# Attention's norm in a fused four-layer kernel: gamma and beta moved off GpSimd, VectorE's order changed, and a transpose of the first mixture issued later

### What is the reference?

```python
h = concatenate([tok(x), txt(x_txt)], axis=1)
# attention over m = layernorm(h)
mn = (m - mu) * rsqrt(var + EPS) * gamma + beta          # [N, L, 64]
q, k, v = mn @ Wq, mn @ Wk, mn @ Wv
g = sigmoid(mn @ Wg + bg)
att = softmax(einsum('slhc,tlhc->sth', q, k) * scale, axis=1)   # over 4 batches
h = h + (einsum('sth,tlhc->slhc', att, v) * g) @ Wo + bo
# mixture 1: 8 experts, the best two of each token
combine = top-2 weights of softmax(m @ router_w.T)
h = h + m + sum_e combine[:, e] * (gelu(m @ w1[e] + b1[e]) @ w2[e] + b2[e])
```

### Which lines change?

The norm of attention now writes only the centred tokens times the inverse deviation, straight into the buffer that TensorE reads, with a column of ones behind them. Gamma and beta enter twice: in the finished gram matrix (gamma by rows and by columns, and the terms with beta from the column sums that the ones give), and in ScalarE's copy of the transposed tokens, where a channel is a partition. That copy goes to `sig`, a second copy makes `ztH` from it. GpSimd keeps only the power. VectorE runs the statistics three groups ahead and behind the variance; ScalarE squares behind its copies. In the first mixture `turn_comb` moves behind the outputs and the spread of unit 7.

```diff
@@ attention, TensorE
-                       z[0:rows_, t, 2 * m:2 * m + 2, :] ..., z[0:rows_, t, :, :]      # 256 columns
+                mm = pe.matmul(ps[:, m, 0:B * D + 1], z[0:rows_, t, P * m:P * m + P], z[0:rows_, t, :],
...
+            pe.wait_ge(S("za_ready"), NG)
+            pe.wait_ge(S("diag_ready"), 1)
+            pe.matmul(ps[:, 2, 0:256], betB, tdiag, start=True, stop=True).then_inc(S("cross_mm"), 1)
@@ mix1_pe, step
+                    if u >= LAG:
+                        outputs(g, par, u - LAG)
+                    elif late(g, 1):
+                        outputs(g - 1, 1 - par, U + u - LAG)
+                    spread(g, par, u)
                     if u == 7 and ahead is not None:
                         ...
                         turn_comb(pe, "m", ahead)
-                    if u >= LAG:
-                        outputs(g, par, u - LAG)
-                    elif late(g, 1):
-                        outputs(g - 1, 1 - par, U + u - LAG)
-                    spread(g, par, u)
@@ attn_v
-                v.tensor_tensor(ztL[:, g], ps[:, 2 + 2 * par:4 + 2 * par, 0:TW], ztH[:, g].bitcast(F32), ALU.subtract)
+                v.tensor_tensor(ztL[:, g], sig[:, par], ztH[:, g].bitcast(F32), ALU.subtract)
...
                 if ahead is not None:
-                    if late(g, 1):
-                        v.wait_ge(S("z1_ready"), g)
                     ln_norm(v, "a", ahead, 1 - par)
                 if far is not None:
-                    ln_stats(v, "a", far, par)
-                if far is not None:
                     var(far, par)
+                if g + 3 < NG:
+                    ln_stats(v, "a", g + 3, 1 - par)
                 low(g, par)
...
             v.wait_ge(S("gram_mm"), NG)
-            v.tensor_copy(gramS[:, :, :], ps[:, 0:2, 0:256]).then_inc(S("gram_out"), 1)
+            link(v.tensor_scalar(tsum[:, 0:2], ps[:, 0:2, B * D], gcol, None, ALU.mult))
+            for m in range(2):
+                ins = v.tensor_scalar(tdiag[:, m, :], ident[:, :], tsum[:, m:m + 1], None, ALU.mult)
+            ins.then_inc(S("diag_ready"), 1)
+            link(v.tensor_scalar(tsum[:, 4:6], tsum[:, 0:2], tsum[:, 2:3], None, ALU.add))
+            for m in range(2):
+                ins = v.scalar_tensor_tensor(gS[:, m], ps[:, m, 0:B * D]..., gcol, gam..., ALU.mult, ALU.mult)
+            link(ins)
+            for m in range(2):
+                ins = v.scalar_tensor_tensor(gS[:, m], bet..., tsum[:, 4 + m:5 + m], gS[:, m], ALU.mult, ALU.add)
+            link(ins)
+            v.wait_ge(S("cross_mm"), 1)
+            v.tensor_tensor(gramS[:, :, :], gramS[:, :, :], ps[:, 2, 0:256]..., ALU.add).then_inc(S("gram_out"), 1)
@@ attn_s
-                s.activation(ztH[:, g], ps[:, 2 + 2 * par:4 + 2 * par, 0:TG * P], ACT.Copy).then_inc(S("z1h_ready"), 1)
+                s.activation(sig[:, par], ps[:, 2 + 2 * par:4 + 2 * par, 0:TW], ACT.Identity, bias=aff[:, 1:2], scale=aff[:, 0:1]).then_inc(S("za_ready"), 1)
+                s.wait_ge(S("za_ready"), g + 1)
+                s.activation(ztH[:, g], sig[:, par], ACT.Copy).then_inc(S("z1h_ready"), 1)
@@ attn_p
-                link(p.tensor_tensor(z3, four(zz[:, par]), row(gam), ALU.mult))
-                p.tensor_tensor(z3, z3, row(bet), ALU.add).then_inc(S("z1_ready"), 1)
...
+            for g in range(NG):
+                ln_pool(p, "a", g, g % 2)
@@ SyncE
+                for n, src in enumerate(("gamma", "beta")):
+                    sp.dma_start(aff[64 * h:64 * h + 64, n:n + 1], A["L0_attn_" + src]...).then_inc(S("row_in"), 16)
```

More of the change, by code:

```diff
@@ L79, in build @@
         bo_col = sb("bo_col", [P, 1])
+        aff = sb("aff", [P, 3])
         lgb = sb("lgb", [P, 2 * E])
@@ L159, in build @@
         with attn:
-            zs1 = sb("zs1", [P, 2, GW], F32, attn)
+            zs1 = sb("zs1", [P, 2, TG * (B * D + 1)], F32, attn)
+            tsum = sb("tsum", [P, 6], F32, attn)
+            tdiag = sb("tdiag", [P, 2, P], F32, attn)
+            betB = sb("betB", [P, 2, D], F32, attn)
             ztL = sb("ztL", [P, NG, 2, TW], F32R, attn)
@@ L184, in og, with z1 @@
         def og(k):
-            return zs1[:, k % 2].rearrange("p (h n) -> p h n", h=2)
+            return zs1[:, k % 2, 0:2 * TW].rearrange("p (h n) -> p h n", h=2)
         NK = 4 * NG
+        def z1(par):
+            return zs1[:, par].rearrange("p (t n) -> p t n", t=TG)
         def mzz(g):
@@ L232, in back @@
             def back(g, par):
-                z = zs1[:, par].rearrange("p (t b d) -> p t b d", b=B, t=TG)
+                z = z1(par)
+                if g == 0:
+                    pe.wait_ge(S("z1_one"), 1)
                 pe.wait_ge(S("z1_ready"), g + 1)
                 if late(g, 2):
-                    pe.wait_ge(S("zt_split"), g - 1)
+                    pe.wait_ge(S("za_ready"), g - 1)
                 for pair in range(2):
                     for t in range(TG):
-                        mm = pe.transpose(ps[:, 2 + 2 * par + pair, P * t:P * t + P], z[:, t, 2 * pair:2 * pair + 2, :].rearrange("p b d -> p (b d)"), ident[:, :])
+                        mm = pe.transpose(ps[:, 2 + 2 * par + pair, P * t:P * t + P], z[:, t, P * pair:P * pair + P], ident[:, :])
                 mm.then_inc(S("z1_turned"), 1)
@@ L245, in back @@
                         last = isinstance(g, int) and g == NG - 1 and t == TG - 1
-                        mm = pe.matmul(ps[:, m, 0:256], z[0:rows_, t, 2 * m:2 * m + 2, :].rearrange("p b d -> p (b d)"), z[0:rows_, t, :, :],
+                        mm = pe.matmul(ps[:, m, 0:B * D + 1], z[0:rows_, t, P * m:P * m + P], z[0:rows_, t, :],
                                        start=first, stop=last, skip_group_check=True)
@@ L250, in gram_pe @@
             steps(pe, lambda g, par, ahead, far: back(g, par))
+            pe.wait_ge(S("za_ready"), NG)
+            pe.wait_ge(S("diag_ready"), 1)
+            pe.matmul(ps[:, 2, 0:256], betB[:, :, :].rearrange("p m d -> p (m d)"), tdiag[:, :, :].rearrange("p m n -> p (m n)"), start=True, stop=True).then_inc(S("cross_mm"), 1)
             pe.wait_ge(S("gram_out"), 1)
@@ L350, in ln_norm @@
             v.wait_ge(S(ph + "rs_ready"), g + 1)
[L351 to L354, removed]
+            if late(g, 2):
+                if ph == "r":
+                    v.wait_ge(S("rtp_ready"), 2 * g - 2)
+                else:
+                    v.wait_ge(S("gram_mm"), g - 1)
+            if ph == "r":
+                dst = zz[:, par].rearrange("p (t b d) -> p b t d", b=B, t=TG)
+            else:
+                dst = z1(par)[:, :, 0:B * D].rearrange("p t (b d) -> p b t d", b=B)
+            v.tensor_tensor(dst, four(cen[:, par]), bc(three(ln_rs[:, par]), D), ALU.mult).then_inc(S("rz_ready" if ph == "r" else "z1_ready"), 1)
         def next_norms_v(v, ph):
@@ L727, in low @@
                 v.wait_ge(S("z1h_ready"), g + 1)
-                v.tensor_tensor(ztL[:, g], ps[:, 2 + 2 * par:4 + 2 * par, 0:TW], ztH[:, g].bitcast(F32), ALU.subtract).then_inc(S("zt_split"), 1)
+                v.tensor_tensor(ztL[:, g], sig[:, par], ztH[:, g].bitcast(F32), ALU.subtract).then_inc(S("zt_split"), 1)
             def var(g, par):
@@ L749, in attn_v @@
             var(1, 1)
+            ln_stats(v, "a", 2, 0)
+            link = once
+            v.wait_ge(S("row_in"), 16 * 10)
+            gcol, bcol = aff[:, 0:1], aff[:, 1:2]
+            link(v.tensor_scalar(tsum[:, 2:3], bcol, float(L), None, ALU.mult))
+            link(v.tensor_copy(betB[:, :, :], bet[:, :].unsqueeze(1).to_broadcast([P, 2, D])))
             steps(v, step)
             v.wait_ge(S("gram_mm"), NG)
-            v.tensor_copy(gramS[:, :, :], ps[:, 0:2, 0:256]).then_inc(S("gram_out"), 1)
+            link(v.tensor_scalar(tsum[:, 0:2], ps[:, 0:2, B * D], gcol, None, ALU.mult))
[3 more added lines that the diff above has]
+            link(v.tensor_scalar(tsum[:, 4:6], tsum[:, 0:2], tsum[:, 2:3], None, ALU.add))
+            gS = gramS[:, :, :].rearrange("p m (b d) -> p m b d", b=B)
+            for m in range(2):
+                ins = v.scalar_tensor_tensor(gS[:, m], ps[:, m, 0:B * D].rearrange("p (b d) -> p b d", b=B), gcol, gam[:, :].unsqueeze(1).to_broadcast([P, B, D]), ALU.mult, ALU.mult)
+            link(ins)
+            for m in range(2):
+                ins = v.scalar_tensor_tensor(gS[:, m], bet[:, :].unsqueeze(1).to_broadcast([P, B, D]), tsum[:, 4 + m:5 + m], gS[:, m], ALU.mult, ALU.add)
+            link(ins)
+            v.wait_ge(S("cross_mm"), 1)
+            v.tensor_tensor(gramS[:, :, :], gramS[:, :, :], ps[:, 2, 0:256].unsqueeze(1).to_broadcast([P, 2, 256]), ALU.add).then_inc(S("gram_out"), 1)
+            v.wait_ge(S("attw_in"), 16 * 10)
+            v.wait_ge(S("x_ready"), 1)
             v.wait_ge(S("attw_in"), 16 * 10)
@@ L1069, in high @@
                 s.wait_ge(S("z1_turned"), g + 1)
-                s.activation(ztH[:, g], ps[:, 2 + 2 * par:4 + 2 * par, 0:TG * P], ACT.Copy).then_inc(S("z1h_ready"), 1)
+                if late(g, 2):
```

(25 more changed lines are left out.)

### Where does the old version spend its time?

The page is one execution under the profiler, slowest core; times in us unless marked ns, Lnnn a source line. Parts: engine busy times, 40 slices in busy tenths (PEclk is TensorE's granted clock), DMA queues, the critical chain, the costliest instruction groups (busy, mean ns, idle before and its releaser), DMA issues.

```text
span 1261.8 us, 15655 instructions
## 1 busy us (share of the span) xinstructions
PE 1093.3 (87%) x5959; PEld 619.0 (49%) x5959; DVE 730.5 (58%) x1413; ACT 423.5 (34%) x629; POOL 300.2 (24%) x193
## 2 busy tenths in 40 slices
PE   2699745579999968998989799998699999999997
PEld 0234334457777733443433477776444444444443
DVE  1899566553444456565657588887344444444442
ACT  1010111123333333444444223332144444444443
POOL 1000087605444421000001244444211111111100
PEclk9799978889999978999999899999599999999998
DMA  8864030000000000000000000000000002000201
GB/s 180 194 151 87 13 66 1 0 3 1 1 1 1 1 25 1 1 1 1 1 1 1 13 26 26 26 26 1 1 1 1 1 2 50 1 1 1 51 1 35
DMA packets 34281, 31.38 MB, mean 25 GB/s; under 512 B 28896, under 2 KB 30560, under 8 KB 32416
## 3 DMA queue, kind: packets, MB, share of 16 engines
q1 hardware_dynamic: 33712, 29.74, 10.6%
q10 hardware_dynamic: 432, 0.59, 0.1%
q0 software_dynamic: 64, 0.07, 0.0%
HBM read 25.53 MB, written 4.82 MB: 24 GB/s over the span
## 4 chain that ended last, share of the span: by engine, by line
PE 65%; DVE 19%; POOL 8%; issue 3%; ACT 3%; DMA 1%; ACTq 0%; SPq 0%; DVEq 0%; POOLq 0%
PE ps L563 11%; PE ps L572 10%; PE ps L297 8%; PE ps L1453 7%; PE ps L503 3%; PE ps L484 3%; PE ps L555 3%; PE ps L308 3%; PE ps L442 3%; DVE hc L914 3%; PE ps L283 2%; POOL zs L1253 2%; POOL ln_rs L384 2%; POOL rot L1290 2%; PE ps L433 2%
## 5 line engine op out<-in xcount | busy, mean ns | idle before, releaser
L384 POOL TENSOR_TENSOR ln_rs<-ln_ve,nhalf 128x12 f32<-128x12 f32 x44 | 100.0, 2273 | 555.7 <-DVE ln_ve L347 342.8
L1185 ACT ACTIVATE hc<-ps 128x768 f32<-128x768 f32 x176 | 133.3, 808 | 168.1 <-PE ps L563 168.1
L958 DVE SCALAR_TENSOR_TENSOR zc<-ztm,ps 128x384 f32<-128x384 f32 x176 | 89.6, 550 | 153.3 <-PE ps L555 153.3
L563 PE MATMUL ps<-zc,gw1x 64*128 64x384 f32 x704 | 139.8, 516 | 0.0
L572 PE MATMUL ps<-hc,gw 128*64 128x384 f32 x704 | 132.8, 499 | 0.0
L914 DVE TENSOR_TENSOR hc<-hact,ps 128x768 f32<-128x768 f32 x88 | 83.9, 953 | 80.9 <-PE ps L494 65.5
L1152 ACT ACTIVATE hact<-ps,fb 128x768 f32<-128x768 f32 x88 | 79.2, 900 | 93.6 <-PE ps L484 93.5
L1453 PE MATMUL ps<-ring,ident 128*128 128x512 f32 x224 | 99.1, 603 | 5.5 <-DVE ring L1549 2.5
L792 DVE TENSOR_TENSOR zs<-sig,ps 128x768 f32<-128x768 f32 x44 | 42.0, 954 | 97.2 <-PE ps L297 97.2
L563 PEld LDWEIGHTS ps<-zc,gw1x 64*128 64x128 f32 x704 | 61.5, 189 | 46.0 <-issue 22.9
L484 PE MATMUL ps<-ztm,fw 64*128 64x384 f32 x352 | 78.3, 523 | 0.0
(11 more groups left out here) (206 smaller groups left out, 1832.7 us busy)
## 6 DMA issues: line engine op xcount, KB each, us to landing
rows<-in_x_rows_dram SPq DMA_DIRECT2D x24, 528.0 KB, 11.7
tabc<-in_tables_dram SPq DMA_DIRECT2D x11, 384.0 KB, 3.0
out_dram<-hid SPq DMA_DIRECT2D x8, 384.0 KB, 4.9
xch<-in_x_dram SPq DMA_DIRECT2D x2, 1024.0 KB, 10.5
lnbuf<-in_x_dram SPq DMA_DIRECT2D x2, 1024.0 KB, 21.8
wdyn<-dynamic_weights SPq DMA_DIRECT2D x8, 144.0 KB, 3.1
out_dram<-hid SPq DMA_DIRECT2D x4, 256.0 KB, 3.7
gw<-in_L_ffn_W_dram SPq DMA_DIRECT2D x3, 256.0 KB, 4.5
```

What stands on the lines that cost most here:

```text
L384: p.tensor_tensor(ln_rs[:, par], ln_ve[:, par], nhalf[:, :], ALU.pow).then_inc(S(ph + "rs_ready"), 1)
L563: mm = pe.matmul(ps[:, 2 * (u % 2) + h, 0:TW], gw1x[half[h], P * e:P * e + P], zc[half[h], u % 4, :], start=True, stop=True)
L958: v.scalar_tensor_tensor(zc[:, u % 4, :], ztm[:, par, u // 8, :], 1.0, ps[:, 4 + u % 2, 0:TW], ALU.add, ALU.mult).then_inc(S("xzc_ready"), 1)
L1185: s.activation(hc[:, u % 4], ps[:, b:b + 2, 0:TW], ACT.Relu).then_inc(S("xh_act"), 1)
```

### How long did it take before?

| what | value |
|---|---|
| median of three runs | 1259.95 us |
| profiled execution | 1263.84 us |
| its span, first to last instruction | 1261.8 us |
| mean granted TensorE clock | 0.943 |
| PE busy | 1093.3 us (87%) |
| DVE busy | 730.5 us (58%) |
| ACT busy | 423.5 us (34%) |
| POOL busy | 300.2 us (24%) |
| chain that ended last | PE 65%, DVE 19%, POOL 8% |

### What happened to the run time?

Faster: a run takes 3.7% less time than it did.

The changed kernel takes 1213.68 us in the median of four runs (1211.57 to 1216.52), where the kernel before takes 1259.95 in the median of three (1258.88 to 1263.41): a ratio of 0.963, with a 95% interval of 0.959 to 0.966. A fourth run of the kernel before took 1296.45 us, in the slower state that some runs fall into, and is left out of the comparison. The span of the profiled execution went from 1261.8 to 1212.6 us, 49.2 us less. The 1219 us of the prediction were 5 us too many; the range held the time. Of the medians' difference of 46.3 us, 41 were forecast.

What follows compares the result with a forecast made beforehand. The prediction took GpSimd to pace attention's norm stage before and VectorE after; 1260 - 32 (norm stage) - 9 (first mixture) = 1219 us, between 1206 and 1231 us 8 times in 10.

Steps and rivals of the forecast that it cites:

- What set the pace before: Attention's norm stage: GpSimd's power (2.27 us), gamma (1.80), beta (2.47) and waits for VectorE repeat every 8.39 us.
- What would set it after: Norm stage: VectorE's five passes of about 0.95 us and two small operations become the limit, about 5.2 us a group.
- The feared other side: Later turn costs 4 us a group (40), TensorE's lower clock leaves 24 gain: about 1276 us; slower by over 0.5%: 0.02.
- The power beside VectorE: Norm stage: GpSimd's power should not hold up VectorE's small operations; one took 0.17 us while the first power ran.
- The tail: After the finished gram matrix: small VectorE operations take about 3.2 us where a copy took 0.7; 2.5 us back.
- The sum of the stage: Norm stage: last norm ready near 211 us, about 35 us less; 2.5 back in the tail; gain about 32 us.
- The first mixture: Unit 7's outputs and spread fill TensorE's 2.3 us wait a group: about 1 us from ten groups, 9 in all.
- The loss that was expected: First mixture: part of the gain is lost when the next spread waits for the turned weights.

### Why was the prediction right, and where its sizes were off?

The time fell because two stages were shortened, by the starts of the same instructions in both traces: the norm stage of attention by 35.1 us, as a group takes 4.87 us there instead of 8.39 once gamma and beta are off GpSimd and VectorE and ScalarE run in the new order; and the first mixture by 13.2, as TensorE works through its waits for the routing weights. The profiled span fell by 49.2 us (1261.8 to 1212.6); the other 0.8 lie before the change's first instruction and are no part of its effect.

- **What set the pace before.** The prediction took GpSimd's chain of power, gamma and beta with a wait for VectorE's norm, 8.39 us a group. That chain is in the trace, but it was not the only limit: behind it stood the order of VectorE's and ScalarE's instructions. With gamma and beta moved and the old order kept, a group took 7.48 us and the kernel 1237.7 us; with the new order and gamma and beta left on GpSimd, 7.06 us and 1235.2 us; with both 4.87 us and 1213.7 us. The prediction gave the reason as the work taken off GpSimd, and took the new order for granted without naming it as a condition; its pace holds only with it. Without the order, sum, centring, squares, variance, power and norm of one group form a loop over three engines, and GpSimd stands idle 5.2 of 7.48 us.
- **What would set it after.** VectorE's passes, as predicted: VectorE is busy 34.3 of 35 us in the middle of the stage, and one more pass of 0.95 us in each group made the group 5.73 us and the kernel 1221.6 us. The feared other side, TensorE at its lower clock setting the pace, did not come: in the same 35 us TensorE was busy 25.1 at a granted clock of 1.00. The pace was predicted at 5.2 us and is 4.87. The term was too large because passes of 0.95 us follow each other every 0.87 us, as the trace before already showed (the sum started at 200.67 us behind the norm of 199.79).
- **The power beside VectorE.** The prediction said that the power would not hold up VectorE's small operations, and it does not: they take 0.17 us in the middle of a power.
- **The tail.** The chain that puts gamma and beta into the finished gram matrix was put at 3.2 us against 0.7 for the copy. It takes 4.0 us from the last gram matmul to the first use, the copy 0.8: 3.2 given back, not 2.5. About 0.5 of the 4.0 are one small step that takes 0.69 us beside a GpSimd operation (`wgL`, low half of the gate weights) and 0.22 where that operation was already done; the prediction had looked for such a delay in the stage's groups, not in the tail. Two sizes beside it were missed and nearly cancel: TensorE does the last transposes and gram matmuls in 3.7 us instead of 6.0, as its granted clock is at 1.00 there and was 0.64 before; but while VectorE works through the chain TensorE is nearly idle, and the next sixteen matmuls run at a granted clock of 0.55 and take 3.68 us instead of 2.00. That the two nearly cancel (2.3 and 1.7 us) is luck.
- **The sum of the stage.** 37.7 us from the pace and the shorter start (the last norm ready at 207.95 us instead of 246.46, less the 0.8), 2.3 from the last gram matmuls, less 3.2 and 1.7, are 35.1. Predicted were 32.
- **The first mixture.** The idea was right: outputs and spread of unit 7 fill the wait for the routing weights. The size, 1 us in each of ten groups and 9 in all, was too small, and it started from a misread wait. The 2.3 us a group was 25.5 us over 11 waits, but one of these is 7.5 us before the first group, which nothing fills; the steady groups waited 1.6. They gained 1.1 each (21.3 to 20.2 us), close to the 1 us forecast though both the wait and the loss behind it were put too high. Two early groups gained 1.4 and 2.7 from turn to turn, and the part after the last turn 1.1: 13.2 in all. With the turn alone put back the mixture took 251.5 us again (251.0 before, 237.8 after) and the kernel 1230.1 us. The loss that was expected, a spread of the next group waiting for the turned weights, does not appear: in one steady group the weights are in SBUF at 509.96 us, and that spread starts at 511.00, behind an outputs step which TensorE has to do anyway. What came back instead is 0.4 us a group of TensorE's own work, 20.13 us busy where it was 19.74.

### What carries over to other kernels?

Where a group runs round several engines, write the chain of one group beside the order of each engine's program: taking work off the busiest engine pays only until the next loop closes, here at 7.48 us instead of 4.87, and moving the statistics a group further ahead opened that loop. Sum the limit engine's passes by their start-to-start times in the timeline, not by their durations. When one engine's program waits early for a slow side product, put work that is ready ahead of that wait, and read such a wait one by one in the timeline: its mean over all groups can hold one long wait that the change can't fill.

### What did the hardware show that was not expected?

**A read shared by VectorE and GpSimd.** Beta on GpSimd took 2.61 us in the steady pace of the kernel before, where VectorE's centring started within 0.02 us of it:

```profile
202.70 0.96 DVE L340 TENSOR_TENSOR lnbuf<-hid,ln_mean 128x768 f32<-128x768 f32 x1
202.71 2.61 POOL L1253 TENSOR_TENSOR zs<-zs,bet 128x768 f32<-128x768 f32 x1
```

It took 1.80 us for the last group of the same kernel, with no VectorE pass beside it, and in the kernel with the new order and gamma and beta left on GpSimd, where the centring starts later: 0.81 us more, about the 0.87 of VectorE's pass. In the changed kernel the last of the eleven powers took clearly longer:

```profile
203.88 0.95 DVE L747 TENSOR_TENSOR ztL<-sig,ztH 128x768 fp32r<-128x768 f32 x1
204.05 2.91 POOL L403 TENSOR_TENSOR ln_rs<-ln_ve,nhalf 128x12 f32<-128x12 f32 x1 [2.60 <-DVE ln_ve L360]
```

2.91 us instead of 2.27, when it begins beside VectorE's low part, which now reads both its inputs from SBUF; the last power of the kernel with one more VectorE pass took 2.91 too. The powers that begin beside a sum, with one input, take 2.27 to 2.35. The Trainium skill, page "SBUF — State Buffer", section "SBUF: two separate sides", says that a VectorE instruction with two SBUF inputs and a GpSimd instruction that reads SBUF exclude each other for the whole instruction, whichever starts first. The slow beta and the slow power agree. The powers of the steady pace do not in full: a centring with two SBUF inputs starts at 200.20 us within the power of 199.18 to 201.45 and takes its usual 0.96 us. In the kernel with the new order and gamma and beta on GpSimd a centring starts only 0.11 us after the power (197.99 and 197.88 us), with 0.96 and 2.27 us for the two. So a power of 12 elements a partition does not keep VectorE out to its end. The measurement decides here.

**TensorE's clock behind a short gap.** Between the last gram matmul and the sixteen matmuls behind the chain (211.67 to 215.66 us) TensorE was busy for 0.67 us. The granted clock of the next stretch was 0.55, near the lower of its two levels (1.2 of 2.4 GHz). The view by stretch has, after the stretch and its length, the busy us of PE, PEld, DVE, ACT and POOL, then the granted clock. In the kernel after:

```profile
215.60:219.40 3.80, 3.74 (x17) 2.71 (x18) 0.01 (x1) 0.00 (x0) 0.00 (x0) 0.55 0.00 0
```

And in the kernel before, where the gap was 0.78 us:

```profile
253.00:256.00 3.00, 2.71 (x18) 1.95 (x19) 0.83 (x2) 0.00 (x0) 0.00 (x0) 1.00 0.00 0
```

The sixteen matmuls paid 1.7 us for it. They took 3.57 to 3.78 us in all four kernels with the chain, and 2.00 in both kernels with the single copy. The Trainium skill, page "TensorE: Matmul & The Clock Gate", has in its section "What's actually happening" the same two levels, with the lower one behind idle time. The trace agrees on the levels; the fall came here behind a gap in which TensorE had two matmuls, so it was not idle throughout. Which part of the gap made the difference no run here tells.
